# An autocorrelation stage rearranged: value bias folded into the residual, context turned later, logits and normalisation moved in the queues

## The chip, the cores and the metric

The kernel runs on one core of one Trainium2 chip. A core has five engines that work through instruction queues of their own: TensorE (PE; PEld is its weight load), VectorE (DVE), ScalarE (ACT), GpSimd (POOL) and SyncE (SP), which here only issues DMAs. The metric is the time of one execution in microseconds on the device; lower is better.

## The reference, cut to what matters

The input `x` is 32 sequences of 64 tokens with 128 features, `ctx` as many. Four sublayers follow one another, each added to `x`.

```python
# 1: attention by autocorrelation, 16 heads folded into the features
q, k, v = layernorm(x) @ Wq + bq, ctx @ Wk + bk, ctx @ Wv + bv      # (L0 weights)
corr = irfft(rfft(q) * conj(rfft(k)))                # along the 64 tokens, per feature
weights, delay = top_k(corr, 4)
agg = sum_i softmax(weights)[i] * roll(v, -delay[i])
x = x + agg @ Wo + bo
# 2: mixture of 8 experts, 2 of them per token, capacity 512 rows each
logits = layernorm(x) @ wg;  scores, two best, gates, place of each token in its expert
x = x + gates * (gelu(rows @ w1 + b1) @ w2 + b2)
# 3: masked softmax attention over ctx, with layernorm after it (L1 weights)
# 4: sum of 8 picked adapters: x = x + x @ sum_k w[k] * W[ids[k]].T + bias
```

Since a softmax sums to one and rolling a constant leaves it as it is, the bias of v passes through `agg` unchanged: `agg @ Wo + bo` with the bias in v is the same as without it plus `bv @ Wo`.

## The kernel before

The 2048 tokens are 16 tiles of 128 rows (two sequences in one tile). Two tiles make a group, so each stage runs over 8 groups. Every engine has its program written out by hand, and semaphores (`s_...`) tie them together. PE carries out its queue in program order, and so do the others; an instruction that waits holds all behind it.

**First stage** (to about 82 us). It computes sublayer 1 and the logits of sublayer 2. It is a software pipeline: in step k each engine works for group k on the spectrum and the projections, for group k-1 on the correlation and its four maxima, for group k-2 on the transposed weights `s` and their spectrum, for group k-3 on the aggregate, output projection and statistics, for group k-4 on the second normalisation and the logits. `on(k, lag)` says whether the group with that lag exists. `sweep` issues the steps: the first five written out, the middle ones as a hardware loop with a register, the last four written out.

Within a step the orders are these. PE: context transposes of k (L793), transposes of s (L802), spectra of x and context (L810, L811), inverse of the correlation (L819, L820), inverse of the aggregate (L827, L828), spectrum of s (L834), transposes of the normalised rows of k-4 (L773), projections q, v and k, each product followed by a bias product in bf16 (L847 to L853), output product with its bias (L783, L785), logits (L863). From step 8 on the output product goes ahead of the transposes at L773. ACT: `sT` (L593), spectrum (L598), correlation (L604), normalisation of group k+1 (L580), exp (L612), turned context (L615), turned rows xT2 (L621), three evictions of q (L628 to L630), three of v (L632 to L636), logits (L640). DVE: second normalisation of k-4 (L1116), max (L1135), differences (L1138), aggregate (L1126), `match_replace` (L1147), v product `sv_g` (L1154), sum and choice (L1161, L1164), q times k `qk_g` (L1172), residual `x1` (L1177) with its statistics (L1181, L1184), variance `ve2` (L1195). From step 8 on the normalisation stands behind the aggregate. POOL: copies each context group to `ctx_g` (L480), issues nine gathers for sublayer 4 in steps 0 to 2 (L505, L509) and raises `ve2` to the power -1/2 (`rstd2`, L499).

A bias enters a product as three bf16 parts (`bias3`), which DVE splits off in `split_biases`: half 0 (bv, bk, bq of layer 0) before its step 0, half 1 (bo of layer 0, bo and beta of layer 1) in step 1. Each half has three vectors of 128, seven instructions (L1084 to L1094).

**Routing** (to about 112 us). DVE turns the logits into one-hot rows, PE counts them (L905, L906), DVE scans (L1248) and places, DVE and POOL mark slots, PE multiplies the table (L919), POOL gathers rows. Between these, PE and ACT compute keys and values of sublayer 3 from the turned context: `keys_values(0..2)` ahead of the count, three ahead of the table, the rest behind it (L886 to L897).

**Experts** (to about 179 us) and the **last stage** (sublayers 3 and 4, another pipeline of 13 steps, paced at first by POOL's gathers at L541) follow.

Of the kernel before, what the change touches and what calls it, by code (L numbers as in the profile page):

```python
# [23 lines left out]
P = 128  # L24
# [70 lines left out]
def build(nc, x, ctx, mask, Wq0, bq0, Wk0, bk0, Wv0, bv0, Wo0, bo0, wg, w1, b1, w2, b2,  # L95
          Wq1, bq1, Wk1, bk1, Wv1, bv1, Wo1, bo1, g0, beta0, WA, bA, ids, weights, consts, out):
    es = ExitStack()
    with es:
# [40 lines left out]
        biasf = sb("biasf", [P, 6 * D])  # L139
        bhi = sb("bhi", [P, 6 * D], BF16)  # L140
        bmid = sb("bmid", [P, 6 * D], BF16)
        bres = sb("bres", [P, 6 * D])
        bias3 = sb("bias3", [P, 6 * D], BF16)
# [15 lines left out]
        ctx_g = sb("ctx_g", [P, PER, D])  # L159
# [75 lines left out]
        b_sel = sb("b_sel", [P, D])  # L235
        a_idx = sb("a_idx", [P, PICKS], I32)
# [60 lines left out]
        s_ctx_copied = sem("s_ctx_copied")  # L297
# [108 lines left out]

        def last_steps(k):
            return k >= GROUPS
# [3 lines left out]
        def _(sp):  # L412
# [51 lines left out]
        def _(pool):  # L464
# [4 lines left out]
            for i, b in ((3, bo0), (4, bo1), (5, beta0)):  # L469
# [7 lines left out]
            def copy_ctx(j):  # L477
                if isinstance(j, int) and j in (0, 2):
                    pool.wait_ge(s_ctx_in0 if j == 0 else s_ctx_in1, 16)
                pool.tensor_copy(ctx_g[:], tiles(ctx_all, j)).then_inc(s_ctx_copied, 1)  # L480

# [6 lines left out]
            copy_ctx(0)  # L488
            deviation(1)

            def step(j, k):
                if k < LAST:
                    pool.wait_ge(s_dft, j + 1)
                    copy_ctx(j + 1)
                if k == 1:
                    deviation(2)
                if on(k, 3):
                    pool.wait_ge(s_var2, j - 2)
                    pool.tensor_tensor(rstd2[:], ve2[:], neghalf[:, 0:PER], ALU.pow).then_inc(s_rstd2_ok, 1)  # L499
                if isinstance(k, int) and k < 3:  # L500

                    if k == 0:
# [5 lines left out]
                    for i in range(3 * k, min(3 * k + 3, PICKS)):  # L508
# [5 lines left out]
            sweep(pool, step, 3, LAST)  # L514
# [55 lines left out]
        def _(act):  # L570
# [3 lines left out]
            for i, b in ((0, bv0), (1, bk0), (2, bq0)):  # L574
# [13 lines left out]
            def step(j, k):  # L588
                if on(k, 2):
# [844 lines left out]
```

## Time and profile before

| | |
|---|---|
| times of the runs, us | 258.62, 258.87, 259.83 (median 258.87) |
| the profiled execution: span, first to last instruction | 256.1 us; its own time is one of the times above, and which isn't told |
| PE, DVE, ACT, POOL busy, us | 197.2, 139.7, 118.7, 111.0 |
| mean granted TensorE clock | 0.879 |

The span leaves out what lies before the first and after the last instruction. The busy time of PE includes stretches at half clock (1.2 instead of 2.4 GHz), where the same work takes up to twice as long.

### The profile page before, as it was taken

What the parts mean: (1) busy time and instruction counts of PE and PEld (TensorE: products, weight loads), DVE (VectorE), ACT (ScalarE), POOL (GpSimd) and SP (SyncE); (2) the same over time, 40 slices, a digit from 0 to 9 for tenths busy, and PEclk for the clock granted to TensorE, in tenths of its full rate; (3) what the DMA queues carried; (4) which work ended last, traced back from release to release, by engine and by line L of the source; (5) the groups of instructions that cost most, each with busy time, mean ns of one, the idle gap of its engine ahead of it and who ended that gap; (6) DMA issues with size and microseconds to landing.
All of it is one profiled execution on the core that took longest, in us unless ns stands there. A gap on an engine that the chain in (4) does not pass through costs nothing.

```text
span 256.1 us, 4381 instructions
## 1 busy us (share of the span) xinstructions
PE 197.2 (77%) x1177; PEld 151.3 (59%) x1177; DVE 139.7 (55%) x602; ACT 118.7 (46%) x297; POOL 111.0 (43%) x129
## 2 busy tenths in 40 slices
PE   7668799999785983849999999995004585789873
PEld 2468699888564862734677776675002363566652
DVE  3687688887974788780111011111044578898760
ACT  2566787775312351334333455433002444688742
POOL 7168411011121029787655442000678788842320
PEclk9997999999996597576999999999655559999999
DMA  7869960000001000011312222111111111210011
GB/s 226 240 170 333 303 234 24 20 20 20 20 22 44 0 3 3 20 42 45 95 46 72 72 72 72 41 41 41 34 56 44 51 44 41 63 41 22 23 42 41
DMA packets 19547, 18.21 MB, mean 71 GB/s; under 512 B 2444, under 2 KB 15946, under 8 KB 19402
## 3 DMA queue, kind: packets, MB, share of 16 engines
q1 hardware_dynamic: 17080, 13.27, 17.2%
q0 software_dynamic: 2432, 4.73, 6.5%
q8 instruction: 7, 0.11, 0.2%
q14 instruction: 10, 0.08, 0.1%
q10 hardware_dynamic: 18, 0.00, 0.0%
HBM read 13.81 MB, written 4.19 MB: 70 GB/s over the span
## 4 chain that ended last, share of the span: by engine, by line
PE 35%; issue 23%; POOL 20%; DVE 7%; DMA 4%; SPq 4%; ACT 3%; DVEq 2%; POOLq 0%; ACTq 0%
PE bank L941 12%; PE bank L951 11%; POOL y_all L541 8%; POOL h_g L518 3%; POOL rstd L556 2%; PE bank L932 2%; POOL xr_g L530 2%; PE bank L1026 1%; DMA xr_g<-expert_rows_in,row_of 1%; PE bank L979 1%; SPq L422 1%; PE bank L996 1%; POOL rstd L499 1%; POOL a_rows L509 1%; ACT xh_g L702 1%
## 5 line engine op out<-in xcount | busy, mean ns | idle before, releaser
L541 POOL DMA_INDIRECT y_all<-expert_rows_out,from_slot x32 | 30.8, 963 | 33.2 <-DMA expert_rows_out<-y_g 24.5
L530 POOL DMA_INDIRECT xr_g<-expert_rows_in,row_of x32 | 33.4, 1045 | 19.3 <-PE bank L932 9.9
L685 ACT ACTIVATE h_g<-bank,cols 128x512 f32<-128x512 f32 x32 | 22.0, 688 | 33.6 <-PE bank L941 33.6
L941 PE MATMUL bank<-xrT_g,w_g 128*128 128x512 f32 x64 | 31.1, 632 | 0.9 <-ACT xrT_g L678 0.9
L951 PE MATMUL bank<-w_all,h_g 128*128 (+1 forms) x256 | 29.9, 275 | 0.0
L951 PEld LDWEIGHTS bank<-w_all,h_g 128*128 128x128 f32 x256 | 29.3, 192 | 0.5 <-issue 0.5
L499 POOL TENSOR_TENSOR rstd<-ve,cst 128x2 f32<-128x2 f32 x8 | 5.6, 699 | 42.2 <-DVE ve L1195 42.2
L1328 DVE TENSOR_TENSOR y_g<-bank,b_b 128x512 f32<-128x512 f32 x8 | 5.5, 692 | 31.7 <-PE bank L951 31.7
L702 ACT ACTIVATE xh_g<-x_all,nmr,rstd 128x128 f32<-128x128 f32 (+1 forms) x32 | 13.5, 482 | 19.4 <-DVE nmr L1367 19.4
L941 PEld LDWEIGHTS bank<-xrT_g,w_g 128*128 128x128 f32 x64 | 12.4, 205 | 14.1 <-issue 13.9
L556 POOL TENSOR_TENSOR rstd<-ve,cst 128x2 f32<-128x2 f32 (+2 forms) x12 | 12.4, 1034 | 17.4 <-DVE ve L1404 17.3
L1013 PE MATMUL bank<-cst,xh_g 128*128 128x128 f32 x16 | 3.9, 337 | 19.6 <-ACT xh_g L702 19.6
L1296 DVE COPY w_g<-w_all 128x512 f32 (+1 forms) x8 | 3.4, 426 | 21.8 <-PE bank L941 21.8
L518 POOL TENSOR_SCALAR h_g<-count,place 128x128 bf16<-128x128 bf16 x11 | 8.6, 799 | 15.1 <-DVE place L1267 15.1
L1346 DVE SCALAR_TENSOR_TENSOR x_all<-y_all,gate,x_all 128x128 f32<-128x128 f32 x16 | 5.6, 357 | 16.4 <-DMA y_all<-expert_rows_out,from_slot 16.3
L1013 PEld LDWEIGHTS bank<-cst,xh_g 128*128 128x128 f32 x16 | 2.2, 168 | 20.3 <-issue 18.3
L658 ACT ACTIVATE vw_all<-bank 128x256 f32<-128x256 f32 x8 | 3.1, 384 | 16.7 <-PE bank L897 16.7
L580 ACT ACTIVATE xh_g<-x_all,nmr,rstd 128x128 f32<-128x128 f32 (+1 forms) x16 | 6.9, 483 | 4.8 <-DVE nmr L1076 4.8
L895 PEld LDWEIGHTS bank<-wo,vT_g 128*128 128x128 f32 x32 | 6.7, 243 | 4.1 <-ACT vT_g L665 3.2
L895 PE MATMUL bank<-wo,vT_g 128*128 128x128 f32 x32 | 7.7, 355 | 1.8 <-ACT vT_g L665 1.8
L509 POOL DMA_INDIRECT a_rows<-in_L_ffn_W,a_idx x8 | 8.0, 1006 | 2.2 <-issue 2.2
L979 PE MATMUL bank<-kT_all,qT_g 128*128 128x128 f32 (+1 forms) x32 | 7.1, 355 | 2.5 <-ACT qT_g L742 2.4
(219 smaller groups left out, 527.9 us busy)
## 6 DMA issues: line engine op xcount, KB each, us to landing
w_all<-in_L_ffn_w SPq DMA_DIRECT2D x1, 2048.0 KB, 11.4
expert_rows_out<-y_g SPq DMA_DIRECT2D x8, 256.0 KB, 2.6
mask_i<-in_mask_Bx1xS_ik SPq DMA_DIRECT2D x1, 1024.0 KB, 7.9
expert_rows_in<-xh_g SPq DMA_DIRECT2D x8, 128.0 KB, 1.8
out<-fin_g SPq DMA_DIRECT2D x8, 128.0 KB, 1.8
ctx_all<-in_ctx SPq DMA_DIRECT2D x1, 768.0 KB, 7.4
cst<-in_constants SPq DMA_DIRECT2D x1, 576.0 KB, 4.2
x_all<-in_x SPq DMA_DIRECT2D x2, 256.0 KB, 3.5
```

The source lines that it names most:

```text
L499: pool.tensor_tensor(rstd2[:], ve2[:], neghalf[:, 0:PER], ALU.pow).then_inc(s_rstd2_ok, 1)
L509: pool.indirect_dma_start(out=a_rows[:, i, :], out_offset=None, in_=WA.rearrange("a o d -> (a o) d"), in_offset=bass.IndirectOffsetOnAxis( ...
L518: last = pool.tensor_scalar(hot_place[:, i, :], count16[:], place[:, i // TILES, i % TILES:i % TILES + 1], None, ALU.is_equal)
L530: pool.indirect_dma_start(out=xr_g[:, e % 2, c, :], out_offset=None, in_=xbuf, in_offset=bass.IndirectOffsetOnAxis(ap=row_of[:, e * SC + c ...
L541: pool.indirect_dma_start(out=y_all[:, t, k, :], out_offset=None, in_=ybuf, in_offset=bass.IndirectOffsetOnAxis(ap=from_slot[:, k, t:t + 1 ...
L556: pool.tensor_tensor(rstd3[:].rearrange("p n t -> p (n t)")[:, cols], ve3[:, cols], neghalf[:, cols], ALU.pow).then_inc(s_rstd3_ok, 1)
L685: act.activation(h_g[:, c, :], bank[1 + c][:, :], ACT.Gelu, bias=cols35[:, bass.ds(HC * e + c, 1)]).then_inc(s_gelu, 1)
L702: last = act.activation(dst[:, t, :], src[:, bass.ds(PER * g + t, 1), :].rearrange("p a d -> p (a d)"), ACT.Identity, bias=nmr3[:, n, t:t ...
L895: pe.matmul(o, vT_g[:, j % 2, t * P:(t + 1) * P], wo1[:], start=True, stop=False)
L941: pe.matmul(bank[1 + c][:, :], w1_g[:, c * P:(c + 1) * P], xrT_g[:], start=True, stop=True).then_inc(s_f1, 1)
L951: last = pe.matmul(bank[6][:, s * D:(s + 1) * D], h_g[:, c, s * P:(s + 1) * P], w2_all[:, bass.ds(e, 1), c, :].rearrange("p a d -> p (a d) ...
L979: last = pe.matmul(bank[7][:, t * P:(t + 1) * P], qT_g[:, t * P:(t + 1) * P], kT_all[:, bass.ds(PER * (j - 2) + t, 1), :].rearrange("p a d ...
```

## The change

Three things, all in the first stage and in what follows it directly.

Biases: q's and k's bias enter by one product of 512 columns ahead of the four projections. The bias of v is left out of v; a vector `vo_b` = bo + bv @ Wo is made once (PE multiplies a replicated bv by Wo in step 1, DVE adds), and POOL adds it to the rows of `x_all`. The output product has no bias product any more. Each half of the bias split now has two vectors, and half 1 is split in DVE's step 8.

Context: `ctx_g` and its copies go; the spectrum reads `ctx_all`. The context is turned for sublayer 3 in the `keys_values` part, evicted there by ACT.

Order: PE's logits move to the start of the following step (lag 5), its transposes to behind the projections and ahead of the output product in every step. ACT takes the spectrum first, and xT2 last, behind the evictions of v. DVE's normalisation moves from the start of a step to behind `match_replace`. v is projected to a bank of its own behind q and k. POOL's nine gathers move from steps 0 to 2 to steps 3 to 5. `sweep` writes out every step, in the first and in the last stage.

```diff
-        def sweep(eng, step, lag, last=GROUPS):
-            for j in range(lag + 1):
-                step(j, j)
-            with eng.Fori(lag + 1, last) as j:
-                step(j, lag + 1)
-            for j in range(last, GROUPS + lag):
+        def sweep(step, lag):
+            for j in range(GROUPS + lag):
                 step(j, j)
...
+            sp.dma_start(bv0_c[:], bv0.unsqueeze(1)).then_inc(s_bv0_in, 16)
+            sp.dma_start(vo_b[:], bo0.partition_broadcast(P)).then_inc(s_bv0_in, 16)
...
+                if on(k, 2):
+                    pool.wait_ge(s_xh, j - 1)
+                    if k == 2:
+                        pool.wait_ge(s_vo_ev, 1)
+                    pool.tensor_tensor(tiles(x_all, j - 2), tiles(x_all, j - 2),
+                                       vo_b[:].unsqueeze(1).to_broadcast([P, PER, D]), ALU.add).then_inc(s_xb, 1)
...
-                if isinstance(k, int) and k < 3:
+                if 3 <= k < 6:
...
 @@ ACT, step @@
+                    act.wait_ge(s_proj, j + 1)
                     act.activation(v_all[:, bass.ds(PER * j, PER), 0, :], v.rearrange("p (t d) -> p t d", t=PER),
...
                 if on(k, 4):
+                    act.wait_ge(s_xT2, j - 3)
+                    if k > 4:
+                        act.wait_ge(s_logit, j - 4)
+                    act.activation(xT2_g[:], bank[7][:, 0:GC], ACT.Copy).then_inc(s_xT2_ev, 1)
...
 @@ ACT, keys and values @@
+            def turned_ctx(j):
+                act.wait_ge(s_ctxT, j + 1)
+                act.activation(tiles(kT_all, j), bank[1 - j % 2][:, 0:GC].rearrange("p (t k) -> p t k", t=PER),
+                               ACT.Copy).then_inc(s_ctxT_ev, 1)
+            turned_ctx(0)
             def keys_values(k):
+                if k < LAST:
+                    turned_ctx(k + 1)
...
 @@ PE, step @@
+                if on(k, 5):
+                    pe.wait_ge(s_xT2_ev, j - 4)
+                    for t in range(PER):
+                        last = pe.matmul(bank[7][:, GC + t * EXPERTS:GC + (t + 1) * EXPERTS],
+                                         xT2_g[:, t * P:(t + 1) * P], wg_s[:], start=True, stop=True)
+                    last.then_inc(s_logit, 1)
                 if on(k, 0):
...
+                    pe.matmul(bank[2][:, :].rearrange("p (n t d) -> p n t d", n=2, t=PER), at_dc[:],
+                              bias3[:, 0:2 * D].rearrange("p (n d) -> p n d", n=2).unsqueeze(2).to_broadcast(
+                                  [P, 2, PER, D]), start=True, stop=False, skip_group_check=True)
+                    for n, w in ((0, wq0[:]), (1, wv0k0[:, D:2 * D])):
+                        for t in range(PER):
+                            last = pe.matmul(bank[2][:, (PER * n + t) * D:(PER * n + t + 1) * D], xcf_g[:, n, t, :], w,
+                                             start=False, stop=True, skip_group_check=True)
+                    last.then_inc(s_qv, 1)
+                    if k > 0:
                         pe.wait_ge(s_v_ev, j)
+                    for t in range(PER):
+                        last = pe.matmul(bank[1][:, t * D:(t + 1) * D], xcf_g[:, 1, t, :], wv0k0[:, 0:D],
+                                         start=True, stop=True)
                     last.then_inc(s_proj, 1)
+                if k == 1:
+                    pe.wait_ge(s_bv0_rep, 1)
+                    pe.matmul(bank[7][:, 0:D], bvo_rep[:], wo0[:], start=True, stop=True).then_inc(s_vo, 1)
                 if on(k, 4):
+                    pe.wait_ge(s_xh2, j - 3)
...
+                        last = pe.transpose(bank[7][:, t * P:(t + 1) * P], xh2_g[:, t, :], ident)
+                    last.then_inc(s_xT2, 1)
+                if on(k, 3):
+                    pe.wait_ge(s_agg, j - 2)
+                    for t in range(PER):
+                        last = pe.matmul(bank[6][:, GC + t * D:GC + (t + 1) * D],
+                                         agg_g[:, 2 * t:2 * t + 2, :].rearrange("p s l -> p (s l)"), wo0[:],
+                                         start=True, stop=True)
+                    last.then_inc(s_outp, 1)
...
 @@ PE, keys and values @@
+            def turn_ctx(j):
...
+                for t in range(PER):
+                    last = pe.transpose(bank[1 - j % 2][:, t * P:(t + 1) * P], ctx_all[:, PER * j + t, :], ident)
+                last.then_inc(s_ctxT, 1)
...
 @@ DVE, step @@
-                if not last_steps(k):
-                    normalise()
                 if on(k, 1):
                     v.wait_ge(s_corr_ev, j)
...
                                         in_values=corr_g[:, q, :], imm_value=CHOSEN)
+                normalise()
                 if on(k, 2):
                     v.wait_ge(s_spec, j - 1)
...
                 if on(k, 3):
                     v.wait_ge(s_outp, j - 2)
+                    v.wait_ge(s_xb, j - 2)
...
+                    v.wait_ge(s_bv0_in, 32)
+                    v.tensor_scalar(bvo_rep[:], ident, 0.0, bv0_c[:], ALU.mult, ALU.add).then_inc(s_bv0_rep, 1)
                 if k == 1:
                     mean_over_deviation(2)
-                    v.wait_ge(s_b1_in, 48)
+                    v.wait_ge(s_vo, 1)
+                    v.tensor_tensor(vo_b[:], bank[7][:, 0:D], vo_b[:], ALU.add).then_inc(s_vo_ev, 1)
+                if k == GROUPS:
+                    v.wait_ge(s_b1_in, 32)
                     split_biases(1)
```

## Rows read from the trace of the kernel before

**Rows 1.** Busy time in a stretch: PE, PEld, DVE, ACT, POOL; clock, DMA.

```profile
40.00:50.00 10.00, 9.74 (x86) 9.18 (x86) 8.44 (x40) 8.04 (x24) 1.05 (x2) 1.00 0.07 18
```

**Rows 2.** Waits of the first stage: total us, times, longest.

```profile
POOL rstd L499 <- DVE ve L1195: 42.2, 8, 6.6
...
DVE xh_g L1116 <- POOL rstd L499: 5.2, 7, 1.1
```

**Rows 3.** Timeline of DVE, one step: start, busy us, instruction, [idle before <-releaser].

```profile
52.38 0.60 DVE L1116 TENSOR_SCALAR xh_g<-x_all,mv,rstd 128x128 f32 x2 [0.97 <-POOL rstd L499]
52.90 0.60 DVE L1135 MAX8 top<-corr_g 128x8 f32<-128x64 f32 x4
...
55.12 0.68 DVE L1154 TENSOR_TENSOR sv_g<-y_all,bank 128x512 f32<-128x512 f32 x1
...
56.31 0.68 DVE L1172 TENSOR_TENSOR qk_g<-q_g,bank 128x512 f32<-128x512 f32 x1
...
59.59 0.60 DVE L1116 TENSOR_SCALAR xh_g<-x_all,mv,rstd 128x128 f32 x2 [0.97 <-POOL rstd L499]
```

**Rows 4.** Timeline of PE, the same step.

```profile
50.56 0.39 PE L819 MATMUL bank<-cst,qk_g 128*128 128x128 f32 x2
...
51.45 0.39 PE L827 MATMUL bank<-cst,sv_g 128*128 128x128 f32 x2
...
53.66 0.44 PE L847 MATMUL bank<-wq,xcf_g 128*128 128x128 f32 x2
...
53.99 0.44 PE L847 MATMUL bank<-wv0k,xcf_g 128*128 128x128 f32 x2
```

**Rows 5.** Timeline of ACT, the same step.

```profile
51.66 0.38 ACT L604 ACTIVATE corr_g<-bank 128x256 f32<-128x256 f32 x1 [0.30 <-PE bank L820]
...
54.98 0.39 ACT L628 ACTIVATE q_g<-bank 128x256 f32<-128x256 f32 x1
...
57.36 0.18 ACT L640 ACTIVATE lg_all<-bank 128x16 f32 x1
```

**Rows 6.** Timeline of DVE, steps 1 to 4.

```profile
20.46 0.69 DVE L1172 TENSOR_TENSOR qk_g<-q_g,bank 128x512 f32<-128x512 f32 x1 [0.51 <-issue]
...
21.99 0.35 DVE L1084 CAST bhi<-biasf 128x384 bf16<-128x384 f32 x1
...
25.24 0.61 DVE L1135 MAX8 top<-corr_g 128x8 f32<-128x64 f32 x4
...
38.46 0.59 DVE L1135 MAX8 top<-corr_g 128x8 f32<-128x64 f32 x4
```

**Rows 7.** Timeline of PE, start of step 2.

```profile
20.26 0.69 PE L793 MATMUL bank<-cst,ctx_g 128*128 128x128 f32 x2 [2.28 <-POOL ctx_g L480]
```

**Rows 8.** Timeline of DVE, tail of the first stage.

```profile
65.94 0.61 DVE L1135 MAX8 top<-corr_g 128x8 f32<-128x64 f32 x4
...
77.00 0.42 DVE L1177 TENSOR_TENSOR x_all<-bank,x_all 128x256 f32<-128x256 f32 x1
...
82.48 0.29 DVE L1206 TENSOR_REDUCE col<-lg_all 128x16 f32<-128x128 f32 x1 [2.49 <-ACT lg_all L640]
```

**Rows 9.** Timeline of SP's issues.

```profile
12.57 0.25 SPq L429 DMA_DIRECT2D rows<-in_L_xattn_bv  x1
```

**Rows 10.** DMA issues, first 40 us: KB each, median us to landing.

```profile
wq<-in_L_xattn_Wq SPq DMA_DIRECT2D x2, 64.0 KB, 3.8
```

**Rows 11.** The page's costliest groups: busy us, mean ns, idle before.

```profile
L509 POOL DMA_INDIRECT a_rows<-in_L_ffn_W,a_idx x8 | 8.0, 1006 | 2.2 <-issue 2.2
```

**Rows 12.** Timeline of PE, routing.

```profile
82.41 1.22 PE L886 MATMUL bank<-kT_all,wk 128*128 128x256 f32 x2
...
89.49 0.28 PE L905 MATMUL bank<-hot,before 128*128 128x256 bf16 x1
...
98.93 0.55 PE L919 MATMUL bank<-hot_id,h_g 128*128 128x64 bf16 x7 [3.15 <-DVE h_g L1282]
```

**Rows 13.** Timeline of DVE, routing.

```profile
90.55 0.68 DVE L1248 TENSOR_TENSOR_SCAN run_s<-cst,bank 128x256 f32<-128x256 f32 x1
```

More of the change, by code:

```diff
@@ L235, in build @@
         b_sel = sb("b_sel", [P, D])
+        vo_b = sb("vo_b", [P, D])
+        bvo_rep = sb("bvo_rep", [P, P])
+        bv0_c = sb("bv0_c", [P, 1])
         a_idx = sb("a_idx", [P, PICKS], I32)
@@ L296, in build @@
         s_bset = sem("s_bset")
-        s_ctx_copied = sem("s_ctx_copied")
+        s_bv0_in = sem("s_bv0_in")
+        s_bv0_rep = sem("s_bv0_rep")
+        s_vo = sem("s_vo")
+        s_vo_ev = sem("s_vo_ev")
+        s_xb = sem("s_xb")
         s_var1 = sem("s_var1")
@@ L475, in _ @@
             pool.wait_ge(s_c_in, 16)
[L477 to L480, printed above, removed]
             def deviation(part):
@@ L507, in step @@
                                                 ).then_inc(s_abg, 16)
-                    for i in range(3 * k, min(3 * k + 3, PICKS)):
+                    for i in range(3 * (k - 3), min(3 * (k - 3) + 3, PICKS)):
                         pool.indirect_dma_start(out=a_rows[:, i, :], out_offset=None,
@@ L512, in step @@
                                                 ).then_inc(s_ag, 16)
-            sweep(pool, step, 3, LAST)
+            sweep(step, 3)
             pool.wait_ge(s_place, 1)
@@ L599, in step @@
                                    ).then_inc(s_dft_ev, 1)
+                if on(k, 2):
+                    act.wait_ge(s_sT, j - 1)
+                    if k > 2:
+                        act.wait_ge(s_spec, j - 2)
+                    act.activation(sT_g[:], bank[4][:, 0:GC], ACT.Copy).then_inc(s_sT_ev, 1)
                 if on(k, 1):
@@ L751, in _ @@
             act.activation(warm[:, 0:1], warm[:, 1:2], ACT.Exp)
-            sweep(act, step, 5)
+            sweep(step, 5)
         @block.tensor
@@ L794, in step @@
-                    last.then_inc(s_ctxT, 1)
+                        pe.matmul(bank[0][:, t * P:(t + 1) * P], xh_g[:, t, :], fwd, start=True, stop=True)
+                        last = pe.matmul(bank[0][:, GC + t * P:GC + (t + 1) * P], ctx_all[:, PER * j + t, :], fwd,
+                                         start=True, stop=True)
+                    last.then_inc(s_dft, 1)
                 if on(k, 2):
                     pe.wait_ge(s_chosen, j - 1)
-                    if k == GROUPS:
-                        pe.wait_ge(s_ctxT_ev, GROUPS)
@@ L804, in step @@
                     last.then_inc(s_sT, 1)
-                if on(k, 0):
-                    pe.wait_ge(s_xh, j + 1)
-                    if k > 0:
-                        pe.wait_ge(s_dft_ev, j)
-                    for t in range(PER):
-                        pe.matmul(bank[0][:, t * P:(t + 1) * P], xh_g[:, t, :], fwd, start=True, stop=True)
-                        last = pe.matmul(bank[0][:, GC + t * P:GC + (t + 1) * P], ctx_g[:, t, :], fwd,
-                                         start=True, stop=True)
-                    last.then_inc(s_dft, 1)
                 if on(k, 1):
@@ L842, in step @@
                         pe.wait_ge(s_qk, j)
-                        pe.wait_ge(s_v_ev, j)
-                    for n, spec, w, part in ((0, 0, wq0[:], 2), (1, 1, wv0k0[:, 0:D], 0)):
-                        for t in range(PER):
-                            o = bank[2][:, (PER * n + t) * D:(PER * n + t + 1) * D]
-                            pe.matmul(o, xcf_g[:, spec, t, :], w, start=True, stop=False)
-                            last = pe.matmul(o, at_dc[:], bias3[:, part * D:(part + 1) * D], start=False, stop=True)
@@ L870, in _ @@
+            sweep(step, 5)
             pe.wait_ge(s_rows_in, 64)
@@ L895, in keys_values @@
                         pe.matmul(o, vT_g[:, j % 2, t * P:(t + 1) * P], wo1[:], start=True, stop=False)
-                        last = pe.matmul(o, at_all[:], bias3[:, 4 * D:5 * D], start=False, stop=True)
+                        last = pe.matmul(o, at_all[:], bias3[:, 2 * D:3 * D], start=False, stop=True)
                     last.then_inc(s_vw, 1)
@@ L1042, in _ @@
             pe.wait_ge(s_masked, 1)
-            sweep(pe, step, 5)
+            sweep(step, 5)
         @block.vector
@@ L1142, in step @@
                 aggregate()
-                if last_steps(k):
-                    normalise()
                 if on(k, 1):
@@ L1197, in step @@
                     v.reciprocal(rs_all[:, bass.ds(j - 1, 1), :], ssum[:])
-            sweep(v, step, 4)
+            sweep(step, 4)
             def whole(ap):
```

116 lines of the change are left out of this document (38 added, 78 removed).

## Prediction

> **What bounds the kernel now.** I read the stretches first [rows 1]: in the middle of the first stage PE is busy 9.74 of 10 us at the full clock, DVE 8.44, ACT 8.04. PE looks like the bound. The waits say otherwise [rows 2]: DVE stood 5.2 us for `rstd2` from POOL, while POOL itself idled 42.2 us waiting for DVE's `ve2`. One step of DVE [rows 3] settles it. It goes from one normalisation at 52.38 to the next at 59.59, 7.21 us: about 6.2 us of its own instructions and 0.97 us of waiting for POOL. So two bounds lie close together: PE's work, and DVE's own round through POOL. Taking work off PE alone would give little; the new place of `normalise` is what opens the round, since POOL's answer is then wanted 2.2 us into the next step.
>
> Below, M(k) is the start of DVE's max (L1135) in step k, which reads the correlation of group k-1. Before, M(7) = 59.59 + 0.52 = 60.11 [rows 3].
>
> **Prices.** DVE [rows 3]: from max to the v product 55.12 - 52.90 = 2.22, on to `qk` 1.19; a normalisation holds the queue 52.90 - 52.38 = 0.52. PE [rows 4]: four fp32 products of 128 columns take 51.45 - 50.56 = 0.89, so 0.22 each; one with its bias product takes 53.99 - 53.66 = 0.33, so the bias is 0.11. A pair of transposes I price like one such product, 0.22, the logits like two, 0.44. From the first correlation product at 50.56 to ACT's eviction at 51.66 [rows 5] is 1.10: 0.89, and 0.21 until the result is there. ACT: the six evictions of q and v start at 54.98, the one after them at 57.36, so 2.38 [rows 5]; one takes 0.38.
>
> **The change on PE.** Per full step, eight bias products go (0.89), the turning of the context goes (0.22), and one bias product of 512 columns comes. The trace has none: at a quarter of the width one costs 0.11, which is a floor, and four times that, 0.44, is the ceiling; I take 0.22, since 0.11 may be mostly weight load. So PE is spared 0.9 us a step, eight times. What is left is logits 0.44, spectrum 0.89, s transposes 0.22, correlation 0.89, inverse 0.89, spectrum of s 0.44, bias 0.22, q and k 0.89, v 0.44, transposes 0.22, output 0.44: 6.0 us. DVE's own 6.2 us would be next, and each step 1 us shorter.
>
> **What the new order makes of it.** PE now issues the logits of group k-5 as the first thing in step k, ahead of the spectrum, and they wait for `s_xT2_ev`. ACT now writes xT2 as the last thing of step k-1, behind all six evictions of q and v; before, it stood ahead of them, and the logits at the end of the step. Behind PE's waiting logits stand spectrum, s transposes, correlation and all the rest. Once around: signal 0.05, logits 0.44, spectrum 0.89, s transposes 0.22, correlation 0.89, inverse 0.89, spectrum of s 0.44, bias 0.22, q and k 0.89 and 0.21 until ACT sees them, six evictions 2.38, xT2 0.38: **7.90 us**. This round sets steps 4 to 5, 5 to 6 and 6 to 7, where 7.21 was measured, and 7 to 8 without the spectrum, 7.0. DVE is slack in it: correlation start plus 1.10, an eviction of 0.38 and 0.1 give M; the normalisation ends at M + 2.8 and the transposes of the same step follow, but ACT takes them only at M + 4.4, when v is out, and PE starts the logits at M + 4.8, having run out of work at M + 3.6. The Trainium skill bears on this (TensorE: Matmul & The Clock Gate, "Architectural detail: the array is 16× 32×32, not 1× 128×128"): PE's queue may fetch weight loads early, but does not reorder the rest. By that rule no spectrum slips past waiting logits and the 7.90 stands; without it a step would be some 6.3 us, rival A's figure. No row of before shows it at this place.
>
> **The first steps gain.** DVE's wait for the ids ahead of its step 0 is not touched, and q's eviction of step 1 hangs on the exp, so `qk` of step 1 still ends near 20.46 + 0.69 = 21.15 [rows 6]. Before, DVE then split three biases from 21.99 until M(2) = 25.24. That goes; a product and an add for `vo_b` come (0.3). M(2) is then set by the correlation: 21.15 + 1.10 + 0.38 + 0.1 = 22.7, if PE is at full clock and ACT free. ACT has the spectrum and sT in front, and PE may be at half its clock, as it was once after 2.28 us of idling, when two transposes took 0.69 [rows 7]: it now has nothing between the second spectrum and the first correlation. Bounds 22.9 and 24.4, I take 23.4. Steps 2 and 3 are each DVE's 3.4 to `qk`, 0.68 for it, then 1.58: 5.7, I take 5.8. M(4) = 35.0 instead of 38.46, **3.4 us earlier** (2.4 to 4.0). Then three steps of 7.90 against 60.11 - 38.46 = 21.65 lose **2.05**, and the fourth, 7.0 against 65.94 - 60.11 = 5.83 [rows 8], loses **1.2**. M(8) = 65.8, **0.15 earlier**: the new round eats the gain of the first steps.
>
> The two new loads on SP's queue (`bv0_c`, `vo_b`) start behind L429, at 12.82 [rows 9]. A load of 64 KB there landed 3.8 us after its issue [rows 10], so they land near 17, about when DVE asks: nothing, at most 1 us, the rest of such a landing. The loads behind them (layer 1's weights, w1, w2, the masks) come some 0.9 us later and are wanted tens of us later. ACT's and POOL's queues lose one broadcast load each. POOL's eight adds of 128x256 for `s_xb` cost at most 1.0 each, by its nearest row [rows 11], in 42.2 us of idling [rows 2]. The nine gathers, 1.006 and about 0.3 between two, move to steps 3 to 5, at most four in a step, 5.2 us, behind that step's rstd and ahead of the next; they end within the 5.8 us of a step: nothing, and without that cover the next normalisation is late by what runs over.
>
> **The tail loses.** From M(8) on DVE hardly pauses [rows 8]: 11.06 us to the last `x1` at 77.00, 5.48 to the last logits at 82.48. The second half of the bias split now stands here, in step 8, between the statistics of group 5 and `ve2`. Three biases took 25.24 - 21.99 less 0.1, so 3.15; two should take between 2.1 and 3.15, by their fixed parts 2.45, all on the path. Second, in the last steps PE did the output product ahead of the transposes, so `x1` came straight behind the normalisation. Now both wait for it: 0.22 + 0.44 + 0.21 and signals, 1.0 for the last group and 0.3 for the one before, less 0.4 for bias products that are gone. Together **3.35** (2 to 4.1). And PE idles over 3 us while DVE splits; if the clock falls there as in [rows 7], the output, inverse and transposes of two groups double: 0 to 2 more, I take **1.0**.
>
> **Routing.** The context's transposes and evictions now stand with the keys and values, and the path goes through here: PE must be through with `keys_values(0..2)` for the count. It took from 82.41 to 89.49 [rows 12], done just as the one-hot rows were, at half clock (0.85 for a product of 256 columns, 0.44 for two transposes). The scan started at 90.55 [rows 13], 0.63 after the count was ready. Now the first product waits for ACT, which turns the context only behind the exp of routing, 1.4 us later; three more pairs of transposes cost 1.3; less 0.8, as the clock is up again by the third. Count 1.9 later, less 0.63 of slack: **1.3** (0.7 to 2.3). The later groups have room: PE stands 3.15 us before the table [rows 12]. Past it one pair of transposes, 0.44, lies beside POOL's fetching of rows.
>
> Unrolled sweeps in the last stage: two of its thirteen steps were looped. I take 0, bounds -1.0 (one whole wait as in [rows 3]) and 0.
>
> **Sum.** Span 256.1 - 0.15 + 3.35 + 1.0 + 1.3 = 261.6. The times of before are 258.62, 258.87 and 259.83; it isn't shown which of them was profiled, so the median stands 2.8 us over the span, the three 2.5 to 3.7. The forecast is 261.6 + 2.8 = **264.4**.
>
> **Rivals.**
> A, the round does not close: the logits find xT2 ready. Then steps 5 to 8 take 6.3, 6.3, 6.3 and 5.7: 6.1 less, 258.3, and with a tail at full clock 257.3. It is the case on the other side. For it: DVE and ACT have only 6.2 and 5.8 us of work a step [rows 1, 3]. Against: the order of both queues is written out and the sum of the round leaves no gap. It decides if ACT is through with v before M + 3.2. Chance 0.15.
> B, the round is there but the rest is cheaper: the tail keeps its clock (-1.0), the split overlaps partly with waiting (-1.5), the first steps gain their 4.0 (-0.6): 261.3, and with routing at its 0.7 260.7. Against: DVE's rows in the tail touch each other. Chance 0.2.
> C, PE's clock falls in the full steps too, since it idles a quarter of them: 5 us of each round double for a step or two, 270. For: [rows 7]. Against: the two gaps of a round are 0.7 and 1.2 us, far below that 2.28. Chance 0.1.
>
> **How the numbers follow.** Forecast 264.4 with 0.55, its own range 261.5 to 267.5. The whole range takes in B and A's upper end: 258.0 to 268.0. Less than 0.5% (257.6 to 260.2) cannot be told from no change here. Faster is A's lower half, 0.1; within 0.5% A's upper half and the mildest of B, 0.15; slower 0.75.
>
> **What would show it.** PE idle about 1.2 us before the logits in steps 5 to 7, released by ACT's xT2; maxima 7.9 us apart there and 5.8 before step 4; DVE's wait for rstd gone; 2.5 us of splitting in step 8; the last `x1` a PE pass behind its normalisation; the count 2 us later against the last logits. I am wrong if the maxima of steps 5 to 7 come 6.3 us apart.

## The result, and the profile after

The changed kernel takes 265.25 us in the median of four runs (264.77 to 268.28), the kernel before 259.35 in four beside them: ratio 1.026 [1.021, 1.031], slower. The profiled execution took 264.77 with a span of 263.0, at a mean granted clock of 0.848 (before 256.1 and 0.879). So the spans of the two profiled executions are 6.9 apart, the medians 5.9. Some executions of any of these kernels are disturbed by a slower state of the chip (two of the four runs of e3 below, two of the six of e5, one each of e1, e4 and e12, the profiled ones of e4 and e5 among them); they are left out of the medians and ratios, and nothing is read from them.

M(k) is again the start of the max in step k. "Tail" is the time from M(8) to the reading of the last logits.

| us | before | after | later by |
|---|---|---|---|
| M(1) | 17.39 | 17.62 | 0.2 |
| M(4) | 38.46 | 35.09 | -3.4 |
| M(5), M(6), M(7) | 45.69, 52.90, 60.11 | 43.09, 51.09, 60.51 | -2.6, -1.8, +0.4 |
| M(8) | 65.94 | 67.77 | +1.8 |
| last logits read | 82.48 | 89.70 | +7.2 |
| DVE's scan of the counts | 90.55 | 98.16 | +7.6 |
| first expert product | 114.70 | 122.11 | +7.4 |
| end | 256.1 | 263.0 | +6.9 |

Nearly all of the loss is in the first stage. First the stretches after (columns as in [rows 1]: us, then PE, PEld, DVE, ACT, POOL busy; clock, DMA). Where PE was busy 9.74 of 10 us it is now busy 8.48, and the clock is no longer full in the stretch behind that.

```profile
40.00:50.00 10.00, 8.48 (x70) 7.93 (x71) 7.84 (x35) 5.69 (x16) 6.26 (x8) 1.00 0.16 48
50.00:60.00 10.00, 8.48 (x59) 7.94 (x58) 6.00 (x28) 5.54 (x16) 4.69 (x6) 0.84 0.09 28
60.00:70.00 10.00, 7.07 (x53) 6.11 (x52) 7.92 (x43) 4.82 (x14) 1.41 (x2) 0.98 0.05 14
70.00:80.00 10.00, 5.73 (x34) 5.09 (x35) 7.78 (x27) 1.41 (x5) 1.40 (x2) 0.87 0.09 26
80.00:90.00 10.00, 6.07 (x27) 5.12 (x27) 3.58 (x16) 1.33 (x5) 1.40 (x2) 0.50 0.09 26
```

The waits of the first stage (total us, times, longest) have new names where [rows 2] had DVE behind POOL's rstd for 5.2 us:

```profile
DVE top L1135 <- ACT corr_g L599: 9.2, 7, 3.0
...
PE bank L773 <- ACT xT_g L634: 3.8, 5, 1.2
```

PE's timeline, from step 6 into step 7, answers to [rows 4]:

```profile
51.73 0.38 PE L822 MATMUL bank<-bias,at_dc 128*128 128x512 bf16 x1
51.95 0.61 PE L827 MATMUL bank<-wq,xcf_g 128*128 128x128 f32 x4
...
54.20 0.44 PE L846 MATMUL bank<-cst,xh_g 128*128 128x128 f32 x2 [0.75 <-DVE xh_g L1118]
54.47 0.61 PE L851 MATMUL bank<-wo,agg_g 128*128 128x128 f32 x4
55.85 0.61 PE L773 MATMUL bank<-wg_s,xT_g 128*128 128x8 f32 x4 [0.76 <-ACT xT_g L634]
...
57.22 0.64 PE L784 MATMUL bank<-cst,ctx_all 128*128 128x128 f32 x2
57.64 0.63 PE L792 MATMUL bank<-cst,s_g 128*128 128x128 f32 x2
58.07 0.63 PE L800 MATMUL bank<-cst,qk_g 128*128 128x128 f32 x2
```

ACT's, the same step, to [rows 5]:

```profile
53.04 0.38 ACT L619 ACTIVATE q_g<-bank 128x256 f32<-128x256 f32 x1 [0.29 <-PE bank L827]
...
55.01 0.38 ACT L628 ACTIVATE y_all<-bank 64x256 f32<-64x256 f32 x1
55.41 0.38 ACT L634 ACTIVATE xT_g<-bank 128x256 f32<-128x256 f32 x1
```

The forecast round can be read off link by link. ACT evicts q and v from 53.04 and goes on without a pause to xT2, 2.37 us later; PE's logits (L773) wait for it, and the spectrum waits behind them. The bias product of 512 columns stands 0.22 ahead of the next product, as taken. What wasn't forecast is the last part of the PE rows: two products of the same kind stand 0.22 us apart in [rows 4] and 0.43 apart from 57.22 on. The clock fell inside a full step. In the full steps PE's gaps, ahead of the transposes and ahead of the logits, were 0.52 and 0.99, then 1.11 and 0.41, then the 0.75 and 0.76 shown. The spectrum (L783) stood right behind the logits each time, at 56.31 here, so PE kept its order.

DVE in the tail answers to [rows 8]:

```profile
72.94 0.26 DVE L1086 CAST bhi<-biasf 128x256 bf16<-128x256 f32 x1
...
75.38 0.17 DVE L1200 TENSOR_SCALAR ve<-mv 128x2 f32<-128x2 f32 x1
...
79.00 0.42 DVE L1177 TENSOR_TENSOR x_all<-bank,x_all 128x256 f32<-128x256 f32 x1 [1.04 <-PE bank L851]
...
84.23 0.42 DVE L1177 TENSOR_TENSOR x_all<-bank,x_all 128x256 f32<-128x256 f32 x1 [1.64 <-PE bank L851]
...
89.70 0.29 DVE L1211 TENSOR_REDUCE col<-lg_all 128x16 f32<-128x128 f32 x1 [2.49 <-ACT lg_all L603]
```

The split stands on DVE's queue for 2.44 us, from 72.94 to 75.38, and the residual `x1` now waits for the output product. PE stood 3.6 us behind that split and came back at half clock; compare [rows 7]:

```profile
77.42 0.69 PE L846 MATMUL bank<-cst,xh_g 128*128 128x128 f32 x2 [3.59 <-DVE xh_g L1118]
```

One more thing stands in DVE's rows. The normalisation of a group takes 0.6 us in most steps, but 0.81 at 53.33 and 1.00 in the tail, where POOL adds `vo_b` at the same time:

```profile
76.30 0.73 POOL L491 TENSOR_TENSOR x_all<-x_all,vo_b 128x256 f32<-128x256 f32 x1
76.37 1.00 DVE L1118 TENSOR_SCALAR xh_g<-x_all,mv,rstd 128x128 f32<-128x128 f32 x2 [0.43 <-POOL rstd L495]
```

It also took 1.17 at 45.33, beside a gather of POOL's; beside another, at 37.35, it took 0.59, so that cause is open. In the full steps this only moves PE's idling from ahead of the logits to ahead of the transposes (the two gaps add up to 1.5 each time, and the step stays 8.00). In the tail it holds up DVE's queue by 0.4, and PE's transposes are waiting for it.

### The profile page after: what moved, and what is told of

The parts are those of the page before. It is cut to its first block, busy times and chain, and to the rows that moved or that the text cites. A ratio compares the mean times of both kernels' runs of the same rounds, so it can differ in the third digit from the quotient of the medians.

```text
span 263.0 us, 4139 instructions
## 1 busy us (share of the span) xinstructions
PE 198.6 (76%) x1123; PEld 153.6 (58%) x1123; DVE 139.5 (53%) x604; ACT 118.5 (45%) x297; POOL 112.1 (43%) x128
## 4 chain that ended last, share of the span: by engine, by line
PE 45%; POOL 14%; issue 13%; ACT 10%; DVE 9%; DMA 5%; DVEq 3%; SPq 0%; ACTq 0%; POOLq 0%
PE bank L943 11%; PE bank L953 11%; POOL y_all L536 7%; POOL h_g L513 3%; PE bank L827 3%; POOL rstd L551 2%; DMA cst<-in_constants 2%; PE bank L934 2%; POOL xr_g L525 1%; DMA y_all<-expert_rows_out,from_slot 1%; PE bank L981 1%; DMA xr_g<-expert_rows_in,row_of 1%; PE bank L808 1%; PE bank L773 1%; PE bank L1028 1%
## 5 line engine op out<-in xcount | busy, mean ns | idle before, releaser
L943 PE MATMUL bank<-xrT_g,w_g 128*128 128x512 f32 x64 | 30.4, 619 | 0.9 <-ACT xrT_g L679 0.9
L703 ACT ACTIVATE xh_g<-x_all,nmr,rstd 128x128 f32<-128x128 f32 x32 | 13.5, 483 | 18.9 <-DVE nmr L1372 18.9
L1015 PE MATMUL bank<-cst,xh_g 128*128 128x128 f32 x16 | 4.2, 355 | 19.6 <-ACT xh_g L703 19.5
L1015 PEld LDWEIGHTS bank<-cst,xh_g 128*128 128x128 f32 x16 | 2.4, 179 | 20.3 <-issue 18.2
L846 PE MATMUL bank<-cst,xh_g 128*128 128x128 f32 x16 | 4.3, 356 | 11.8 <-DVE xh_g L1118 11.8
L846 PEld LDWEIGHTS bank<-cst,xh_g 128*128 128x128 f32 x16 | 1.9, 164 | 13.8 <-DVE xh_g L1118 13.8
L1135 DVE MAX8 top<-corr_g 128x8 f32<-128x64 f32 x32 | 4.8, 213 | 9.2 <-ACT corr_g L599 9.2
L575 ACT ACTIVATE xh_g<-x_all,nmr,rstd 128x128 f32<-128x128 f32 x16 | 6.9, 484 | 5.1 <-DVE nmr L1078 5.1
L634 ACT ACTIVATE xT_g<-bank 128x256 f32<-128x256 f32 x8 | 3.1, 383 | 13.5 <-PE bank L846 13.4
```

Of the source, the lines that this page charges most:

```text
L575: last = act.activation(xh_g[:, t, :], x_all[:, bass.ds(PER * j + t, 1), :].rearrange("p a d -> p (a d)"), ACT.Identity, bias=nmr1[:, bass ...
L703: last = act.activation(dst[:, t, :], src[:, bass.ds(PER * g + t, 1), :].rearrange("p a d -> p (a d)"), ACT.Identity, bias=nmr3[:, n, t:t ...
L943: pe.matmul(bank[1 + c][:, :], w1_g[:, c * P:(c + 1) * P], xrT_g[:], start=True, stop=True).then_inc(s_f1, 1)
L1015: last = pe.transpose(bank[0][:, t * P:(t + 1) * P], xh3_g[:, t, :], ident)
```

## The experiments

All were timed beside the kernel before, whose medians were 258.8 to 259.4. Except where an experiment says otherwise it is an edit of the changed kernel (265.25). In all profiled executions of the experiments and of the changed kernel the time is 1.8 to 2.0 us above the span.

**Is it the round?** (e1) The PE block of the logits moves from the head of the step to behind the inverse of the correlation:

```
-                if on(k, 5):            # PE: logits, at the head of step k
+                ... last.then_inc(s_corr, 1)
+                if on(k, 5):            # PE: the same block, here
```

> PE's logits move from the start of a step to behind the correlation products; nothing else changes. Theory (the round PE logits, spectrum, correlation, projections, ACT q, v, xT2 sets the step): the spectrum and the correlation no longer stand behind ACT's last eviction, so the maxima of DVE in steps 5 to 7 come 6.2 to 6.4 us apart instead of 8.0, 8.0 and 9.4, and the first stage ends 6 to 8 us sooner: 257.5 to 260. Rival 1 (PE's fallen clock is what makes steps 5 to 8 long, the order of the logits is not): maxima stay 8 apart, 263 to 265. Rival 2 (another wait of the same length takes its place, since ACT's xT2 is still last): 7.2 or more apart, 262 to 264.

Measured 259.23 (9 runs), ratio to before 1.001 [0.998, 1.005]: 6 us back. The maxima of steps 4 to 8 stand 6.56, 6.36, 6.64 and 6.87 apart. PE has no gap left ahead of the logits, and 0.52, 0.29, none and 0.50 ahead of the transposes of steps 4 to 7 (the rows are of step 6, the logits L800 behind the correlation L793):

```profile
46.61 0.39 PE L793 MATMUL bank<-cst,qk_g 128*128 128x128 f32 x2
46.84 0.39 PE L792 MATMUL bank<-cst,qk_g 128*128 128x128 f32 x2
47.06 0.39 PE L793 MATMUL bank<-cst,qk_g 128*128 128x128 f32 x2
47.28 0.51 PE L800 MATMUL bank<-wg_s,xT_g 128*128 128x8 f32 x4
```

M(4) to M(8) takes 26.43 us against 32.68 in the changed kernel. The tail is nearly as long (21.35). So the place of a product group that takes 0.46 us cost 6.25 us of the stage, of which 1.6 came by the clock (e6). M(1) to M(8) differs by more, 42.99 against 50.15, but the other 0.9 lies between M(2) and M(3), which this edit doesn't touch (the profile of the changed kernel has a stretch of half clock in step 2, see below).

**Which link of it?** (e2) ACT evicts xT2 ahead of v's three evictions; PE as in the changed kernel.

```
                     ... q's evictions ... .then_inc(s_q_ev, 1)
+                if on(k, 4):            # ACT: xT2, ahead of v
+                    act.wait_ge(s_xT2, j - 3) ... .then_inc(s_xT2_ev, 1)
                     act.wait_ge(s_proj, j + 1)
```

> ACT takes xT2 between the evictions of q and of v; PE's order stays that of the changed kernel. Theory: the round loses the three evictions of v (1.19 us), but then hangs on DVE's normalisation, at max + 2.8, transposes 0.3, eviction 0.38, logits, spectrum, s transposes and the 1.58 from correlation to max: 7.0 to 7.1 apart in steps 5 to 7, one us less per step, 261 to 262.5. Rival (ACT's place of xT2 is not in the round, only PE's order counts): no change, 265. Rival (v's evictions, now later, hold up the v product or the next spectrum's eviction): slower than 265.

Measured 262.82 (4 runs), ratio 1.013 [1.008, 1.019], just above the 261 to 262.5 expected. A full step takes 7.04 instead of 8.00, as the theory had it, but the tail is 22.96, 1.0 longer. Of v's three evictions, 1.18 us, 0.96 leave the round; ACT now waits for PE's transposes instead, which PE does last. The round is still the bound: both of its links count.

**The split of the biases** (e3) goes from step 8 to behind the sweep.

```
-                if k == GROUPS:
-                    v.wait_ge(s_b1_in, 32)
-                    split_biases(1)
...
             sweep(step, 4)
+            v.wait_ge(s_b1_in, 32)
+            split_biases(1)
```

> The second half of the bias split leaves DVE's step 8 and stands behind the first stage, where DVE waited 2.49 us for the last logits. Theory (it lay on the path in full, and the idling of PE behind it let the clock fall): 2.5 us for the split and 0.5 to 1.5 for the clock, so 261 to 262.5, and PE at full clock through step 9. Rival (DVE's tail was waiting for PE anyway, so the split was mostly hidden): less than 1 us, 264 to 265.

The profiled execution took 259.63, with a span of 257.8. Only it and a run of 262.52 can be compared, and there is no interval. The trace is clearer: the tail is 17.86 instead of 21.93, 4.07 less, more than the 2.44 of the split itself. PE no longer idles 3.6 us, and the clock in 70 to 80 is 1.00 instead of 0.87. The split now lies from 82.42 to 85.00, inside DVE's wait for the last logits (0.21 of that wait is left, of 2.49), and costs nothing.

**The output product ahead of the transposes from step 8 on**, as before the change (e4):

```
+                if k < GROUPS: turn_xh2(); output()
+                else:          output(); turn_xh2()
```

> From step 8 on PE does the output product ahead of the transposes, as the kernel before did; all else as in the changed kernel. Theory: the last x1 comes straight behind its normalisation again; 1.0 us for the last group at full clock, 1.6 at half, 0.3 to 1.0 for the one before: 262.8 to 264. Rival (x1 waits for the inverse product at half clock in any case): less than 0.5 us, 264.8 to 265.2.

Measured 263.33 (4 runs), ratio 1.016 [1.012, 1.021], so 1.9 us back. No trace shows from which wait: the profiled execution can't be used.

**The three together** (e5: logits behind the correlation, split behind the sweep, output first):

> The three edits at once: logits behind the correlation, the second half of the split behind the first stage, the output product first from step 8 on. Theory (three separate costs, each on the path): the first gave 6.0, the split 4.0 in one profile (2.5 of its own and the clock's 1.5), the output order 1.7; they add to 11.7 with some overlap of the clock's share: 254 to 256, faster than the kernel before. Rival (the clock's share comes back elsewhere in the tail as soon as PE idles at another place): 256 to 259, no faster than before.

Measured 254.43 (4 runs), ratio 0.981 [0.975, 0.988]: 10.8 us faster than the changed kernel and 4.8 faster than the one before.

**Is the clock a cause of its own?** (e6) The changed kernel with products of 256 bf16 columns on PE that nothing reads, where it idles:

```
+            def fill(n):
+                for i in range(n):
+                    pe.matmul(bank[4][:, GC:2 * GC] ..., ones16[:], ones16[:] ..., start=True, stop=True)
...
+                    fill(6 if k < 8 else 4)      # ahead of the logits
+                    fill(6 if k < 8 else 16)     # ahead of the transposes of the normalised rows
```

> The changed kernel with bf16 products of 256 columns into a free half of a bank, six ahead of the transposes and six ahead of the logits in steps 4 to 7 (0.11 us each, shorter than the idle time there), sixteen and four from step 8 on. They are read by nobody. Theory (what is above the round's 7.9 in steps 6 to 7, 9.4, and 1 to 2 us of the tail, is PE's half clock after idling): the maxima stay 8.0 apart in all of steps 5 to 7, the granted clock stays at its full level to about 80 us, 262 to 263.5. Rival (the long step 7 has another cause, or the fillers only delay PE): 9.4 stays, 265 or more.

Measured 260.34 (10 runs), ratio 1.004 [1.000, 1.008]: 4.9 us back, with no order changed. Of that, 0.9 is between M(1) and M(4), ahead of the first filling product, and isn't their doing; from M(4) to the last logits it is 3.95. The clock is full from 30 us on:

```profile
50.00:60.00 10.00, 9.80 (x81) 8.78 (x80) 7.83 (x41) 5.67 (x16) 3.88 (x5) 1.00 0.09 28
60.00:70.00 10.00, 9.07 (x78) 7.92 (x78) 8.52 (x41) 4.32 (x12) 1.40 (x2) 1.00 0.09 27
70.00:80.00 10.00, 8.26 (x74) 7.41 (x73) 6.88 (x26) 1.41 (x5) 2.11 (x3) 1.00 0.07 19
80.00:90.00 10.00, 8.76 (x61) 6.72 (x58) 5.92 (x21) 3.86 (x13) 0.69 (x1) 1.00 0.08 23
```

The full steps are 8.00, 8.00 and 8.00, then 7.06, and the tail 19.60. That parts the first stage's loss into order and clock: the round is 8.00 at any rate; the step of 9.42 was 8.00 plus 1.42 of clock; of the tail's 21.93, 2.33 were clock. The pattern holds over the other profiles: e3, e8 and e9, with the gaps of the changed kernel, have one step of 9.63 or 9.64 from M(6) to M(7). So has e2 (9.46), with gaps of 0.53, 0.53 and 1.32, but 0.8 of it is no clock: its normalisation took 1.39 instead of 0.59 there, and in e2 the round runs over it. e6, e7, e10 and e11 have no such step, nor has e1, with gaps of 0.52, 0.29 and none.

The clock also fell once ahead of the full steps, in the changed kernel's step 2, behind gaps of 0.91 and 0.48:

```profile
22.46 0.96 PE L815 MATMUL bank<-sT_g,cst 128*128 128x256 f32 x2
...
23.64 1.06 PE L827 MATMUL bank<-wq,xcf_g 128*128 128x128 f32 x4
```

M(2) to M(3) took 6.43 there. In e1, e2, e3, e6, e7, e8, e10 and e11 it took 5.50 or 5.51. e3 runs the same instructions up to there, with gaps of 1.09 and 0.49, and its clock stayed up (four such products took 0.61). So this fall is scatter from one execution to the next.

**The order of e5, with 12 such products ahead of each transposing from step 8 on** (e7):

> e5 with twelve filling products of 256 columns ahead of PE's transposes from step 8 on, and nothing in the full steps. Theory: PE idles in the tail of e5 too, at half clock from its second half on; filled, the tail's output, inverse and transposes run at full clock: 1 to 2 us less than e5, 252.5 to 254.5. Rival (in the tail of e5 the path runs over DVE and POOL, PE's clock hardly matters): within 0.5 us of e5 or slower.

Measured 255.15 (6 runs), ratio 0.983 [0.977, 0.988]; span 252.2, tail 18.39. Against 254.43 without the products that is no gain, and no difference that can be told.

**The split in step 1**, where it stood before, but with two vectors (e9):

```
                     v.tensor_tensor(vo_b[:], bank[7][:, 0:D], vo_b[:], ALU.add).then_inc(s_vo_ev, 1)
+                    v.wait_ge(s_b1_in, 32)
+                    split_biases(1)
```

> The second half of the bias split goes back to DVE's step 1, where the kernel before has it, now with two vectors; all else as in the changed kernel. Theory: the max of step 2 waited 1.2 us for the correlation in the changed kernel, so a split of 2.5 costs 1.3 there, and the tail gets its 2.5 and a share of the clock back: net 1.2 to 2.8 less, 262.3 to 264. Rival (steps 1 and 2 have no slack at all: it costs 2.5 there): 264 to 265.

Measured 264.25 (4 runs), ratio 1.017 [1.008, 1.025]. The tail is 18.59, 3.3 less, but M(1) to M(2) takes 7.22 instead of 5.21. I had reckoned with 1.3 for that, and it is 2.0. The 0.7 more come from two lines of DVE, which took 1.0 longer:

```profile
22.36 0.28 DVE L1086 CAST bhi<-biasf 128x256 bf16<-128x256 f32 x1
22.72 0.88 DVE L1088 TENSOR_TENSOR bres<-biasf,bhi 128x256 f32<-128x256 f32 x1
23.53 0.74 DVE L1089 COPY bias<-bhi 1x256 bf16<-1x256 bf16 x1
24.34 0.29 DVE L1091 CAST bmid<-bres 128x256 bf16<-128x256 f32 x1
24.71 0.43 DVE L1093 TENSOR_TENSOR bres<-bres,bmid 128x256 f32<-128x256 f32 x1
```

The same two instructions took 0.42 and 0.21 in step 8 of the changed kernel. Beside them POOL adds `vo_b` to two groups:

```profile
22.59 1.60 POOL L491 TENSOR_TENSOR x_all<-x_all,vo_b 128x256 f32<-128x256 f32 x2 [2.29 <-DVE vo_b L1193]
```

Each of the two DVE instructions ends within 0.2 of one of POOL's adds (23.6 and 24.3 against about 23.4 and 24.2), and the next ones have their old length. The Trainium skill (SBUF — State Buffer, "Who interferes with whom") says that DVE and GpSimd share a pair of ports under an exclusive lock, taken by a DVE instruction with two inputs in SBUF and by copies in certain modes; these rows agree, with 1.0 us lost.

**What is left in routing and at the first expert.** (e10) The version of e7 with 57 more of these products: 20 ahead of the table's marks, 6 ahead of its last part, 24 ahead of the first transposes of fetched rows, 7 ahead of the first expert product.

> The version of e7 (255.15), with idle-time products of 256 bf16 columns on PE in routing too: 20 ahead of the marks of the table, 6 ahead of its last part, 24 ahead of the first transposes of fetched rows and 7 ahead of the first expert product. Theory: what is left of the clock's price lies where PE waits in routing and then starts at half clock. The first expert's products took 5.9 us in the changed kernel against 3.44 for a later one, so the time falls by about 2.5, to 252.6 (251.5 to 253.5). Rival: the products stand in the way as much as they give back, or the start is paced by DVE and by the fetched rows, and the time stays at 255 (254.5 to 255.7).

Measured 255.7 (6 runs, 253.92 to 257.67), ratio 0.989 [0.984, 0.994]; the rival is nearer. The trace shows the clock's part as the theory had it, and then how it is lost. The first expert's products take 3.67 instead of 5.37 in e7 (the 5.9 of the expectation is the kernel before; the changed one took 5.19), and POOL's first fetch of expert results is at 174.41, against 176.36 in e7. From there to the end e7 takes 75.84, the kernel before 75.83 and the changed one 76.06, but this run 77.69. DVE waited there for the landing of one of these fetches, which it didn't at this place in e7:

```profile
222.97 0.35 DVE L1370 SCALAR_TENSOR_TENSOR x_all<-y_all,gate,x_all 128x128 f32<-128x128 f32 x1 [1.26 <-DMA y_all<-expert_rows_out,from_slot]
```

The 1.26 of this wait are the larger part of the 1.85 lost; whether the earlier start brings it about or it is scatter stays open.

**Is PE's smaller work worth anything?** (e11) The version of e7 with 8 products, 0.89 us, put in ahead of the v projection of each step.

```
                         pe.wait_ge(s_v_ev, j)
+                    fill(8)
```

> The version of e7 with 8 further products of 256 bf16 columns a step, 0.89 us of PE, ahead of the v projection: as much PE work as the change took away. Theory that the change's gain is PE's work: a step has 6.4 us between maxima and PE 6.0 of work; with 6.9 of work PE is the bound, the maxima stand 7.0 apart, four steps lose 0.6 each and the time is 257.6 (256.8 to 258.4). Rival: DVE's round sets the 6.4 and PE's work fits beside it, then the maxima stay 6.4 apart and the time is 255.2 (254.5 to 255.9), and the gain of 4 us over the kernel before came of the order alone.

Measured 256.41 (4 runs), ratio 0.989 [0.983, 0.996], between the two. The maxima stand 6.42, 6.95, 6.87 and 6.64 apart, and M(1) to M(8) takes 43.80 instead of 42.99 (before: 48.55). So by these profiles the spared PE work is worth 0.8 us of the 5.6 that e7 gains up to M(8). Another 2.6 are between M(1) and M(2), where the split has gone from step 1 and POOL no longer copies the context; the rest is order. The difference of the two medians, 1.3, holds scatter of later stages too.

**Could the kernel before have the clock as well?** (e12) The kernel before, with 12 products ahead of its transposes from step 8 on and nothing else.

> The kernel before, with 12 products of 256 bf16 columns on PE ahead of its transposes from step 8 on, and nothing else. It tells how much of e7's gain over the kernel before is a clock held up in the tail that the kernel before could have as well. Theory: the tail of 16.54 us falls to about 15.5, the time by 0.8 to 1.5 to 258.2 (ratio 0.995), so most of e7's 4 us are the change's own. Rival: the clock was up in the tail of before already, ratio 1.00. Third way: it falls by 3 or more (ratio 0.988 or less) and e7's gain is mostly this.

Measured 260.38 (11 runs), ratio 1.007 [1.003, 1.011]: slower, which none of the three cases had. Its clock is full from 60 to 90, and yet the tail is 18.13 instead of 16.54. PE has little idling in this tail, and the products stand in the way, 1.3 us each time:

```profile
73.75 1.47 PE L771 MATMUL bank<-ones 128*128 128x256 bf16 x12
75.06 0.38 PE L777 MATMUL bank<-cst,xh_g 128*128 128x128 f32 x2
```

So e7's gain over the kernel before doesn't come of such products; e5, which has none, has it too.

**The unrolled last stage**, looped again for ACT and PE (e8):

```
-            sweep(step, 5)
+            looped(pe, step, 5)     # the loop form of before; the same on ACT
```

> The changed kernel with the last stage's sweep as a loop again, on ACT and PE, as before the change; the first stage stays written out. From the first expert product to the end the changed kernel takes 140.89 us and the one before 141.40. If the written-out steps gave the 0.5, this stretch goes back to about 141.4; if it was scatter, it stays at 140.9 (within 0.2).

One run: 263.29, span 261.3. From the first expert product to the end it takes 140.96, the changed kernel 140.89. By this one run, unrolling is worth nothing here. The 0.5 against the kernel before (141.40) is in the experts: their first product group took 5.93 us there and 5.19 after, partly at half clock, and from POOL's first fetch to the end the changed kernel is 0.2 slower.

## Why the forecast came out, and which of its steps did not

264.4 was forecast and 265.25 measured, within the range and on the side with most chance. The main mechanism is shown: the round closes as written (e1 opens it, e2 shortens it by a link). That the total came so near is in part luck. Up to M(8) and in the tail the kernel lost 7.2 us where 4.2 was forecast, and routing, the stages behind it and the step from span to time took 2.2 of these 3.0 off again. Rival B didn't happen either: the tail kept no clock, and the split showed in full. Point by point:

- **First steps.** M(4) at 35.0 forecast, 35.09 measured, by two misses that cancel. M(2) came at 22.83 and not at 23.4, below even the lower bound, since PE was at full clock there. Then steps 2 and 3 took 6.43 and 5.83 instead of 5.8 each, the first with its stretch of half clock. Without that it would be 5.5, and M(4) 0.9 earlier.
- **The round.** 7.90 forecast, 8.00 and 8.00 measured for steps 4 to 6. The step without a spectrum took 7.26, and 7.06 once the clock is held (e6), against 7.0. Right. With it goes rival A. The idling inside a round was 1.5 and not 1.9, and ahead of the logits 0.99, 0.41 and 0.76 and not 1.2, as the longer normalisations moved part of it to the transposes.
- **Step 6 to 7, missed.** 7.90 forecast, 9.42 measured. I had put the clock's fall in full steps into rival C, at 0.1, because gaps of 0.7 and 1.2 are far below the 2.28 of [rows 7]. The gaps were of that size, some 1.5 us in each 8, and it fell. From one long stop I had read that a single long gap is what it takes. e6 fills the short ones and the 1.42 go. The Trainium skill (TensorE: Matmul & The Clock Gate, "A second HAM failure mode: psum-queue depth-cycling") says that frequent short idling between groups of products can make the clock swing as well; the trace agrees, with one step of 9.42 behind gaps of 1.11 at most. For C's price, 5 us a step, there was only this one step. So M(8) came 1.8 later where 0.15 earlier was forecast.
- **The split in the tail.** 2.45 forecast, 2.44 measured on DVE's queue.
- **The tail's clock, undersized.** I took 1.0 of bounds 0 to 2; holding the clock gives 2.33 (21.93 to 19.60). Without it the tail is 3.06 longer than before, against the 3.35 forecast; in all it is 5.39 longer, against 4.35.
- **Routing, oversized.** 1.3 forecast, 0.4 measured. The late start was right: the first product of keys and values stood 0.07 ahead of the logits' reading, now 1.32 behind it. But from there to the count PE takes 6.41 us (91.02 to 97.43) instead of 7.08, with the transposes in it, since the clock is up from about the third group on. I had credited that with 0.8, and it gave about 2.0. The count is 0.72 later against the logits, which is about DVE's slack of 0.63. The 0.4 of the scan are something else (below).
- **Hidden work, in part.** The loads for `vo_b` landed 2.0 and 2.9 us after their issue, ahead of their use; POOL's adds took 0.7 to 0.8 each, and no engine waited for the gathers. Their own time is hidden as forecast. But I had priced them only as time on POOL's queue: beside them DVE's normalisation took 0.81 and 1.00 instead of 0.59, which holds up the tail by 0.4, and e9 lost 1.0 in the same way.
- **The unrolled sweep.** 0 forecast. Right (e8).
- **From span to time.** I put 2.8 on the span, the distance of the median of before. In the profiled execution it is 1.8, and the median stands 2.25 above its span. The kernel before, in every run timed beside the experiments, takes 1.7 to 1.9 more than its span. So its profiled execution took about 257.9 and was none of the three times given; it was quicker than these, which is why the spans are 6.9 apart and the medians 5.9. The span is 1.4 longer than the 261.6 forecast, so two misses of opposite sign make the total look better than its terms.

## What to carry to other kernels

A short product group at the head of an in-order queue is as late as its input: before moving one, walk once around all queues from its input back to itself, and put the group where the engine has other work ahead of it. Ask of an order that leaves the matmul engine short gaps in every step whether the clock stays up, and price both. Products put in to hold the clock pay only where the engine really idles; in a dense stretch they are just work.

## What the runs showed of the hardware that was not expected

- The granted clock fell with PE busy 8.48 of 10 us and no gap over 1.11 us before it (1.32 in e2). In full steps it did so in the changed kernel, e2, e3, e8 and e9, always between M(6) and M(7). Why there and not a step earlier is open. In step 2 it fell in one execution and not in another with nearly the same gaps.
- DVE's instructions of 0.42 and 0.21 us took 0.88 and 0.74 beside POOL's adds on SBUF (e9), and a pair of normalisations of 0.59 took 1.00 beside one add, in the changed kernel, e3 and e6 alike.
- From the logits' reading to the scan DVE takes 8.43 to 8.46 us in every profile after the change (e4's left aside) and 8.07 before (8.06 in e12), with this stop of 0.45 that no engine is named for. It is there in e6 with the count ready 1.4 us ahead of the scan, so the count isn't its cause. The cause is open:

```profile
97.34 0.25 DVE L1247 RECIPROCAL col<-col 128x16 f32<-128x16 f32 x1
98.05 0.19 DVE L1249 TENSOR_TENSOR gate<-col 128x32 f32<-128x32 f32 x1 [0.45 <-issue]
98.16 0.68 DVE L1253 TENSOR_TENSOR_SCAN run_s<-cst,bank 128x256 f32<-128x256 f32 x1
```
